# Who adds b2: moving a bias between TensorE, GpSimd and VectorE in a graph layer

### Which function is being tuned?

```python
h = jnp.maximum(_layernorm(x, axis=-1), 0.0)
msg = jax.nn.relu(h[src] + edge_attr)
agg = jax.ops.segment_sum(msg, dst, num_segments=x.shape[0])
u = jax.nn.relu(((1.0 + eps) * h + agg) @ W1 + b1)
out = x + u @ W2 + b2
```

### Which lines change?

In a group of four blocks, GpSimd adds `b2` to `x_t` in place in the first, VectorE does so in the third, and TensorE puts it into `ps_o` in the second and the fourth, with one bf16 product over all 128 rows for each. GpSimd does so for block c - 8 in its step c, VectorE for block c - 9; in the diff the first `add_b2` is GpSimd's. The last 12 blocks stay with VectorE. TensorE now waits ahead of every block for the one four blocks earlier to leave its bank; before, it waited ahead of every second block for the one three blocks earlier. VectorE's final add waits for the engine that added `b2`. One mask instruction at the start goes away (`b2_rows` now covers 128 rows).

```diff
+        def in_tail(i, c):
+            return isinstance(i, int) and i * U + c >= N_BLOCKS - B2_TAIL
+        def b2_by_pool(i, c):
+            return c % BATCH == 0 and not in_tail(i, c)
         def b2_by_dve(i, c):
-            return isinstance(i, int) and i * U + c >= N_BLOCKS - B2_BY_DVE
+            return c % BATCH == 2 or in_tail(i, c)
+        def b2_by_pe(i, c):
+            return c % 2 == 1 and not in_tail(i, c)
...
+            def add_b2(i, c):
+                pool.wait_ge(h_ready, no(i, c) + 1)
+                pool.sem_inc(pairs_seen, 1)
+                nc.gpsimd.tensor_tensor(x_t[:, c, :, :], x_t[:, c, :, :],
+                                        b2_sb[:, 0, :].unsqueeze(1).broadcast_to([128, TILES, D]), ALU.add).then_inc(xb_by_pool, 1)
...
             def add_b2(i, c):
+                if not b2_by_dve(i, c):
+                    return
...
-                if b2_by_dve(i, c):
-                    dve.wait_ge(xb_ready, no(i, c) + 1 - (N_BLOCKS - B2_BY_DVE))
+                if b2_by_pool(i, c):
+                    dve.wait_ge(xb_by_pool, i * UB + c // BATCH + 1)
+                elif b2_by_dve(i, c):
+                    dve.wait_ge(xb_ready, dve_b2_count(i, c))
...
             def down(i, c):
                 ps = ps_o[c % 4]
-                with_b2 = not b2_by_dve(i, c)
-                if c % 2 == 0:
-                    at_least(pe, o_ready, no(i, c) - 2)
-                    for b in range(2 if with_b2 else 0):
-                        rows = slice(32 * b, 32 * b + 32)
-                        te.matmul(ps_o[(c + b) % 4][:], b2_ones[rows, :], b2_rows[rows, :, :].rearrange("p j f -> p (j f)"),
-                                  start=True, stop=False, skip_group_check=True)
+                at_least(pe, o_ready, no(i, c) - 3)
+                if b2_by_pe(i, c):
+                    te.matmul(ps[:], b2_ones[:], b2_rows[:, :, :].rearrange("p j f -> p (j f)"), start=True, stop=False,
+                              skip_group_check=True)
                 pe.wait_ge(uT_ready, no(i, c) + 1)
                 for j in range(TILES):
                     last = te.matmul(ps[:, 128 * j:128 * j + 128], uT[:, c % 4, 128 * j:128 * j + 128], w2_sb[:],
-                                     start=(j == 0 and not with_b2), stop=(j == TILES - 1), skip_group_check=True)
+                                     start=(j == 0 and not b2_by_pe(i, c)), stop=(j == TILES - 1), skip_group_check=True)
```

More of the change, by code:

```diff
@@ L62 @@
 assert X_EARLY >= EARLY and UB % Z_SLOTS == UB % EA_SLOTS == AHEAD % Z_SLOTS == UP % V_SLOTS == 0
-B2_BY_DVE = 12
+B2_TAIL = 12
 B2_LAG = 9
+B2_POOL_LAG = 8
 GATHER_LEAD = 3
@@ L236, in gnn_layer @@
         xb_ready = sem("xb_ready")
+        xb_by_pool = sem("xb_by_pool")
         o_ready = sem("o_ready")
@@ L296, in pair_no, with dve_b2_count @@
             return i * UP + c // 2
+        def in_tail(i, c):
+            return isinstance(i, int) and i * U + c >= N_BLOCKS - B2_TAIL
+        def b2_by_pool(i, c):
+            return c % BATCH == 0 and not in_tail(i, c)
         def b2_by_dve(i, c):
-            return isinstance(i, int) and i * U + c >= N_BLOCKS - B2_BY_DVE
+            return c % BATCH == 2 or in_tail(i, c)
+        def b2_by_pe(i, c):
+            return c % 2 == 1 and not in_tail(i, c)
+        def dve_b2_count(i, c):
+            if in_tail(i, c):
+                return i * U + c + 1 - (N_BLOCKS - B2_TAIL) * (BATCH - 1) // BATCH
+            return i * UB + c // BATCH + 1
         def run_edges(stage, i, c, lag=0):
@@ L480, in _ @@
                                     pattern=[[-1, 128]], channel_multiplier=1).then_inc(s_pool, 1)
-            pool.wait_ge(s_pool, 5)
-            nc.gpsimd.affine_select(out=b2_mask[:], in_=b2_mask[:], compare_op=ALU.not_equal, fill=1.0, base=-32,
-                                    pattern=[[-1, 3]], channel_multiplier=1)
             iota(reach[:], [[GROUP, STARTS // (2 * WINS)], [0, 2 * WINS]], first=2 * GROUP - 2 * WIN_EDGES)
@@ L558, in step @@
                 run_edges(normalise_edges, i, c, Z_LAG)
+                if (c - B2_POOL_LAG) % BATCH == 0 and not (isinstance(i, int) and i * U + c - B2_POOL_LAG >= N_BLOCKS - B2_TAIL):
+                    run(add_b2, i, c, B2_POOL_LAG)
             pool.wait_ge(s_ind, 16)
@@ L585, in in_any_order @@
                         in_offset=None, bounds_check=NODES - 1, oob_is_err=False).then_inc(g_agg, 16)
+            pool.wait_ge(s_prm, 64)
             with pool.If(ordinary(pool) == 0):
-                pipeline(pool, step, RELATIVE_LAG)
+                pipeline(pool, step, B2_POOL_LAG)
             with pool.Else():
@@ L806, in step @@
                     run(reciprocals, i, c, 1)
-                if b2_by_dve(i, c - B2_LAG):
-                    run(add_b2, i, c, B2_LAG)
+                run(add_b2, i, c, B2_LAG)
                 if (c - SELECT_LAG) % 2 == 1:
@@ L989, in _ @@
             act.wait_ge(s_b2, 1)
-            sc.activation(b2_rows[0:64, :, :], b2_mix[0:64, :].unsqueeze(1).broadcast_to([64, TILES, D]),
+            sc.activation(b2_rows[:, :, :], b2_mix[:, :].unsqueeze(1).broadcast_to([128, TILES, D]),
                           ACT.Copy).then_inc(s_der, 1)
@@ L1114, in dense @@
                     pe.wait_ge(g_uT, n + 1)
-                    te.matmul(ps_o[0][:], b2_ones[0:32, :], b2_rows[0:32, :, :].rearrange("p j f -> p (j f)"),
+                    te.matmul(ps_o[0][:], b2_ones[:], b2_rows[:, :, :].rearrange("p j f -> p (j f)"),
                               start=True, stop=False, skip_group_check=True)
```

### What did one profiled run look like?

The page is one execution under the profiler, slowest core; times in us unless marked ns, Lnnn a source line. Parts: engine busy times, 40 slices in busy tenths (PEclk is TensorE's granted clock), DMA queues, the critical chain, the costliest instruction groups (busy, mean ns, idle before and its releaser), DMA issues.

```text
span 640.7 us, 15599 instructions
## 1 busy us (share of the span) xinstructions
PE 589.6 (92%) x3723; PEld 445.9 (70%) x3723; DVE 495.2 (77%) x1331; ACT 570.1 (89%) x1332; POOL 322.9 (50%) x572
## 2 busy tenths in 40 slices
PE   1017999999999999999999999999999999999997
PEld 0015777777777777777777777777777777777776
DVE  4846787787788788788788778778788778877774
ACT  1674599999999999999999999999999999999993
POOL 7667654644654654654564645645645545511000
PEclk9998999999999999999999999999999999999999
DMA  7466789888989889988889888988989889876324
GB/s 261 133 205 187 241 253 294 266 277 267 287 276 295 273 257 299 278 264 285 284 256 281 284 263 289 283 258 290 283 255 296 266 265 301 263 229 210 121 100 152
DMA packets 123884, 162.21 MB, mean 253 GB/s; under 512 B 19987, under 2 KB 58128, under 8 KB 123852
## 3 DMA queue, kind: packets, MB, share of 16 engines
q10 hardware_dynamic: 53122, 99.67, 48.0%
q1 hardware_dynamic: 64458, 49.32, 25.4%
q0 software_dynamic: 6272, 12.86, 6.6%
HBM read 97.39 MB, written 64.40 MB: 253 GB/s over the span
## 4 chain that ended last, share of the span: by engine, by line
PE 90%; POOL 3%; DMA 2%; ACT 2%; DVE 2%; issue 1%; ACTq 0%; POOLq 0%; DVEq 0%
PE ps_o L1088 30%; PE ps_u L1075 27%; PE ps_h L1068 16%; PE ps_h L1060 13%; PE ps_o L1084 5%; DMA xs_t<-in_x,ind_t 2%; POOL xs_t L494 1%; ACT h_t L937 1%; POOL z_t L511 1%; DVE stats L611 0%; ACT uT L955 0%; ACTq L349 0%; DVE e_stats L630 0%; POOL reach L462 0%; ACT hT L950 0%
## 5 line engine op out<-in xcount | busy, mean ns | idle before, releaser
L937 ACT ACTIVATE h_t<-x_t,nbias,rstd 128x128 f32<-128x128 f32 x784 | 321.3, 488 | 1.4 <-DVE nbias L761 0.9
L1088 PEld LDWEIGHTS ps_o<-w_sb,uT 128*128 128x128 f32 x1568 | 198.8, 192 | 70.2 <-issue 69.2
L494 POOL DMA_INDIRECT xs_t<-in_x,ind_t x196 | 198.4, 1012 | 58.5 <-issue 52.1
L798 DVE TENSOR_TENSOR o_t<-ps_o,x_t 128x512 f32<-128x512 f32 x196 | 133.8, 683 | 116.5 <-PE ps_o L1088 116.5
L1088 PE MATMUL ps_o<-w_sb,uT 128*128 128x128 f32 x1568 | 216.5, 281 | 0.0
L1075 PE MATMUL ps_u<-hT,w_sb 128*128 128x512 f32 x392 | 204.7, 604 | 3.7 <-ACT hT L950 3.6
L1060 PE MATMUL ps_h<-ident,h_t 128*128 128x128 f32 x784 | 118.6, 274 | 34.8 <-issue 34.8
L511 POOL TENSOR_SCALAR z_t<-xs_t,rstd,nbias 128x128 f32<-128x128 f32 x184 | 83.0, 457 | 130.3 <-DVE nbias L761 76.0
L611 DVE BATCH_NORM_STATS2 stats<-x_t 128x6 f32<-128x256 f32 x392 | 147.1, 418 | 0.0
L955 ACT ACTIVATE uT<-ps_u,b_sb 128x512 f32<-128x512 f32 x196 | 132.8, 678 | 3.6 <-PE ps_u L1075 3.6
L1068 PE MATMUL ps_h<-sel,m_hi 128*128 128x344 f32 (+1 forms) x392 | 125.3, 333 | 0.3 <-DVE m_lo L772 0.3
(11 more groups left out here) (83 smaller groups left out, 209.6 us busy)
## 6 DMA issues: line engine op xcount, KB each, us to landing
out<-o_t ACTq DMA_DIRECT2D x97, 512.0 KB, 3.3
x_t<-in_x ACTq DMA_DIRECT2D x91, 512.0 KB, 5.5
v_t<-msgs SPq DMA_DIRECT2D x294, 66.0 KB
msgs<-z_t SPq DMA_DIRECT2D x48, 264.0 KB
ea_t<-in_edge_attr SPq DMA_DIRECT2D x48, 256.0 KB
xs_t<-in_x,ind_t POOLq DMA_INDIRECT x196, 3.1
x_t<-in_x SPq DMA_DIRECT2D x6, 512.0 KB, 9.0
ind_t<-in_indices SPq DMA_DIRECT2D x43, 4.0 KB, 5.2
```

The costliest lines, as they stand in the source:

```text
L494: pool.indirect_dma_start(out=xs_t[:, slot, j, :], out_offset=None, in_=x, in_offset=bass.IndirectOffsetOnAxis(ap=ind_t[:, slot, 0, j:j + ...
L798: ve.tensor_tensor(o_t[:, s, :, :].rearrange("p j f -> p (j f)"), ps_o[c % 4][:], x_t[:, c, :, :].rearrange("p j f -> p (j f)"), ALU.add). ...
L937: last = sc.activation(h_t[:, c % H_SLOTS, j, :], x_t[:, c, j, :], ACT.Relu, bias=nbias[:, k, o + j:o + j + 1], scale=rstd[:, k, o + j:o + ...
L1088: last = te.matmul(ps[:, 128 * j:128 * j + 128], uT[:, c % 4, 128 * j:128 * j + 128], w2_sb[:], start=(j == 0 and not with_b2), stop=(j == ...
```

### What were the times without the change?

| what | us |
|---|---|
| time, median of 3 runs | 639.6 |
| the profiled execution: time / span | 642.53 / 640.7 |
| TensorE matmul busy (share of the span) | 589.6 (92%) |
| ScalarE busy | 570.1 (89%) |
| VectorE busy | 495.2 (77%) |
| GpSimd busy | 322.9 (50%) |
| share of TensorE in the chain that ended last | 90% |
| `down`, product with W2 (L1088), on that chain | 30% |
| `down`, product that adds b2 (L1084), on that chain | 5% |
| one final add of VectorE, 128x512 (L798) | 0.683 |
| first and last start of a b2 product | 54.9 and 603.6 |

### Did it help?

The edit saved 2.4% of the run time.

The changed kernel takes 624.59 us (median of 4 runs, 624.17 to 624.69) against 639.99 for the kernel before; the ratio is 0.9755, with an interval of 0.9737 to 0.9773. Spread over the 92 pairs of blocks that had b2 products, the 15.4 us are 0.167 us in a pair: 5.97 us become about 5.80.

A forecast was written before the change was run, and what follows sets the result against it. TensorE sets the pace at 5.97 us a pair and would need 5.71, but ScalarE's 5.77 caps the gain near 0.20; less 0.04 for interlocking, 0.16 in 92 pairs is 15 us, giving 624.5 us, between 616 and 634.

The forecast's parts named there:

- The price of b2 on TensorE: TensorE's steady stretch: two b2 products hold 0.32 us and lengthen the W2 product by 0.20, 0.52 us in a pair.
- the feared way to a slower kernel: Exposed weight load and type change before W2's product, GpSimd slowing VectorE: a pair gains 0.1 us, about 649 us; slower 0.09.
- ScalarE as the cap: Steady stretch: ScalarE, 96.6% busy or 5.77 us in a pair, is untouched and caps the gain near 0.20 us.
- The moved additions: b2 on VectorE (some 0.7 us in 12) and GpSimd (about 1.8 us in 12) should fit, three or more steps early.

### Why the prediction came true

**The main cause.** The time fell from 640.0 to 624.6 us because TensorE, which set the pace of the steady stretch, spends 0.22 us on b2 in a pair of blocks instead of 0.52. Two things make that up. With the new form alone (one 128-row product in every block, nothing moved) the kernel took 633.6 us, 6.4 us less: the two 32-row products side by side took 0.32 us and made the product behind them 0.20 us longer, while two 128-row products take 0.44 and leave the one behind them at 0.89 us. Moving b2 of every second block to GpSimd and VectorE brought the other 9.0 us. Of the 0.30 us that TensorE saved in a pair, 0.17 came through, since ScalarE was nearly full as well.

**The price of b2 on TensorE** was right where it was read from rows: 0.52 us in a pair, the 0.20 us behind the products counted as theirs. The new product was estimated at 0.26 us from the message sums and takes 0.22 on the chain. That the 128-row weight load might stay exposed was the feared way to a slower kernel; it did not come about, for the chain shows the product with W2 starting right behind it.

**ScalarE as the cap** was right in kind. The prediction put ScalarE's own work at 5.77 us in a pair, so that TensorE's saving could not all come through. With TensorE's b2 product left out of the changed kernel, the time fell by 7.8 us only, to 616.8, though the 0.22 us in each of 92 pairs are 20 us; ScalarE was then busy for 20.00 of 20 us in four of five stretches of 20 us. With ScalarE's bias and relu cut to three quarters of its columns instead, the time fell to 618.0 us, and TensorE took 86% of the chain that ended last instead of 64%. So the changed kernel is held by both engines together: it gains when either has less to do.

**The sizes** were off by a little, in both directions. ScalarE's own pair is 5.72 us by the time without TensorE's b2 product (640.0 - 616.8 = 23.2 us less over 92 pairs, taken from 5.97), not 5.77. In that run its instructions follow one another almost without a pause, and from start to start they take 0.385 us for each of eight that normalise, 0.57 for each of two with bias and relu, 0.48 for each of two copies, 0.41 for the messages and half of 0.22 for `std`: 5.70 us. The busy share reads a little high because a record runs on beside the next instruction (0.49 us for one that normalises), and ahead of a pause that tail counts as busy. TensorE's own pair is 5.67 us where nothing interrupts it, not 5.71, and 5.73 on average with ScalarE's work cut. The prediction allowed 0.04 us above ScalarE's work for two nearly full engines; it is 0.08, for the changed kernel takes 5.80 a pair. The two errors cancel, and so it is partly luck that the predicted 624.5 us stand so near to the measured 624.6.

**The moved additions** fit, as forecast. Without both of them the kernel took 623.3 us beside 639.1 for the kernel before on that chip, a ratio of 0.976, as with them; without VectorE's alone 623.7 us. VectorE went from 16.2 to 18.1 us busy in 20 on average and GpSimd from 10.4 to 13.8, and taking the additions away again gained nothing that can be measured.

**The wait for the bank of `ps_o`**, loosened by the change, plays no part: with the old wait put back the changed kernel took 624.3 us. What sets the last 0.08 us of a pair is not settled by a run. The fullness of both engines is shown to be needed for it, the additions on VectorE and GpSimd are shown not to be. The trace of the changed kernel points to two hand-overs. From 100 to 560 us TensorE's weight load for the product with W1 stood idle for 8.4 us, 5.8 of them for ScalarE's copy `hT`, where in the kernel before it stood idle for 0.1; ScalarE stood idle ahead of `std`, which needs VectorE's statistics, for 3.8 us (instruction and count, busy time and mean ns, idle time before and what ended it):

```profile
...
L1101 PEld LDWEIGHTS ps_u<-hT,w_sb 128*128 128x128 f32 x318 | 51.1, 189 | 8.4 <-ACT hT L976 5.8 <-issue 1.5
...
L951 ACT ACTIVATE std<-stats,lneps 128x20 f32<-128x20 f32 x40 | 12.9, 322 | 3.8 <-DVE stats L653 1.2
...
```

Ahead of `std` ScalarE had stood idle for 16.0 us in the kernel before, when it had time to spare. No run took away either wait alone.

### What carries over to other kernels?

Price an instruction on the busiest engine by what the chain loses with it, the stretched instruction behind it included: two small products side by side looked cheap at 0.32 us for two blocks and cost 0.52, more than the 0.44 of two full ones. Before counting on such a saving, read the next engine's busy share in the same stretch: at 96% it leaves about 0.2 us in six, whatever the first engine is freed of. Work may go to engines with slack nearly free; here it was done three or four steps before its result is needed, and no run tried it later.

### What did the runs show of the hardware?

A 128-row bf16 product of 512 columns has a record of 0.379 us and the 32-row one of 0.384 us, yet on the chain the first takes 0.22 us and a pair of the second 0.32. The record of a pipelined product is not its price.

A small operation of GpSimd, three offsets in each partition, grew when VectorE got its addition. Groups by line between 100 and 560 us, of the kernel before, of the changed kernel, and of the changed kernel without VectorE's addition (busy time and mean ns of one, then idle time before it and what ended that):

```profile
L552 POOL TENSOR_TENSOR rel<-v_t,base 128x3 f32<-128x3 f32 x77 | 17.7, 230 | 49.4 <-DMA v_t<-msgs 45.5 <-PE ps_h L1068 2.5 <-POOL base L541 0.4
```

```profile
L566 POOL TENSOR_TENSOR rel<-v_t,base 128x3 f32<-128x3 f32 x79 | 29.3, 371 | 73.4 <-DMA v_t<-msgs 63.9 <-PE ps_h L1094 8.1 <-POOL base L555 0.4
```

```profile
L566 POOL TENSOR_TENSOR rel<-v_t,base 128x3 f32<-128x3 f32 x79 | 19.6, 248 | 65.3 <-DMA v_t<-msgs 56.5 <-PE ps_h L1094 7.6 <-POOL base L555 0.4
```

From 230 ns it went to 371, and back to 248 with VectorE's addition gone. One instance, in the changed kernel's instructions in order of time, shows how:

```profile
...
300.70 0.67 DVE L813 TENSOR_TENSOR x_t<-x_t,b_sb 128x512 f32<-128x512 f32 x1
300.92 1.12 POOL L566 TENSOR_TENSOR rel<-v_t,base 128x3 f32<-128x3 f32 x1 [1.39 <-PE ps_h L1094]
...
301.30 0.67 DVE L671 SCALAR_TENSOR_TENSOR z_t<-z_t,ea_t 128x512 f32<-128x512 f32 x1
...
```

GpSimd's operation lasts until 302.04 us, just past two VectorE instructions in a row (to 301.97), each with two inputs from SBUF. The Trainium skill (GPSIMD Engine Reference, Specifications) says that GpSimd's SBUF interfaces are shared with VectorE and contend with its instructions that have two SBUF inputs; this case's trace agrees, with 1.12 us for an operation whose median is 0.21 us. Here it cost nothing: with VectorE's addition gone and the operation back at 248 ns, the kernel took 623.7 us, as with it.
